# Combine weights of a mixture-of-experts layer: spread over partitions by DMA and multiplied in SBUF, in place of a selection matmul

## The diff under test

The fp32 combine weights (not split) are transposed along with the split ones and kept in 16 rows at partitions 32 to 47 of an SBUF tile (`cf`). For each pair of experts two DMAs on the SyncE queue each copy one 2 KB row of it to 64 partitions (`cb`), 128 KB per DMA, 16 DMAs per batch, 128 in all. The tiles `cb` are single buffered: the spread of the next batch is issued once the units of the running batch have been through VectorE. VectorE multiplies `cb` by silu in SBUF while it waits for h3, and then does the bias-add-and-multiply from PSUM. The selection matmul, its 512 KB of constants and their conversion are gone. `cT` is still made, for the expert biases.

```diff
-        sel = sb("sel", [P, (NP - 1) * P], F32R)
+        cb = [kmf[:, 8 + i, :].bitcast(F32) for i in range(NP - 1)]
+        cf = [ptf[2 * E:3 * E, 12 + i, :] for i in range(2)]
...
+            def spread_c(b, parity, first, after_last):
+
+                for p in range(first, after_last):
+                    if isinstance(b, int) and b == 0:
+                        sp.wait_ge(c_kept, 1)
+                    elif p == 1 or p > 3:
+
+                        sp.wait_ge(h_done, (b - 1) * NP + (max(p, 3) + 1))
+                    for e in range(2):
+                        own = cf[parity][2 * (p - 1) + e:2 * (p - 1) + e + 1, :]
+                        sp.dma_start(cb[p - 1][INTER * e:INTER * (e + 1), :],
+                                     own.unsqueeze(1).broadcast_to([1, INTER, T])).then_inc(cb_in[p - 1], 16)
+
+            def batch_transfers(b, parity):
+
+                if not (isinstance(b, int) and (b == 0 or b == LAST)):
+                    load_xf(b + 1, 1 - parity)
+                if not (isinstance(b, int) and b == LAST):
+                    spread_c(b + 1, 1 - parity, 1, 8)
+                if not (isinstance(b, int) and b == 0):
+                    store_out(b - 1)
+                if not (isinstance(b, int) and b == LAST):
+                    spread_c(b + 1, 1 - parity, 8, NP)
...
-                last = three_pass(ps_h3[par], w13_hi[:, 1, p, :], w13_lo[:, 1, p, :], xs_hi, xs_lo)
-                if p >= 1:
-                    if p == 1:
-                        pe.wait_ge(cT_ready, b + 1)
-                    last = nc.tensor.matmul(ps_c[par][:, :], sel[:, P * (p - 1):P * p], cT[b_parity(b, par, p)],
-                                            start=True, stop=True)
-                last.then_inc(h3_ready, 1)
+                three_pass(ps_h3[par], w13_hi[:, 1, p, :], w13_lo[:, 1, p, :], xs_hi, xs_lo).then_inc(h3_ready, 1)
...
+                nc.scalar.activation(cf[parity], ps_m[2 * E:3 * E, :], ACT.Identity).then_inc(c_kept, 1)
                 nc.scalar.activation(cT[parity], ps_m[:, :], ACT.Identity).then_inc(cT_ready, 1)
...
+                nc.vector.tensor_copy(comb[:, :, 2 * E:3 * E], c).then_inc(combine_ready, 1)
...
                 dve.wait_ge(silu_done, q + 1)
+                gate = silu[p % 3]
+                if p >= 1:
+                    dve.wait_ge(cb_in[p - 1], b * 32 + 32)
+                    gate = gated[p % 3]
+                    nc.vector.tensor_tensor(gate, cb[p - 1], silu[p % 3], ALU.mult).then_inc(gated_done, 1)
+                    dve.wait_ge(gated_done, b * (NP - 1) + p)
                 dve.wait_ge(h3_ready, q + 1)
...
-                nc.vector.scalar_tensor_tensor(gated[p % 3], ps_h3[par], b13c[:, 1, p:p + 1], silu[p % 3],
-                                               ALU.add, ALU.mult).then_inc(gated_done, 1)
-                dve.wait_ge(gated_done, b * (NP - 1) + p)
-                nc.vector.tensor_tensor(hbuf[p % 3], ps_c[par][:, :], gated[p % 3], ALU.mult).then_inc(h_done, 1)
+                nc.vector.scalar_tensor_tensor(hbuf[p % 3], ps_h3[par], b13c[:, 1, p:p + 1], gate, ALU.add, ALU.mult
+                                               ).then_inc(h_done, 1)
```

More of the change, by code:

```diff
@@ L97, in use_number @@
     return b * len(USES) + (after_first - len(USES) + USES.index(name))
-IDENT, MASK, SEL, TRI, REV = 0, P, 2 * P, 2 * P + (NP - 1) * P, 2 * P + (NP - 1) * P + EG * EG
+IDENT, MASK, TRI, REV = 0, P, 2 * P, 2 * P + EG * EG
 ONES = REV + E
@@ L128, in shape_constants @@
     c[:, MASK:MASK + P] = np.where(allowed, 0.0, MASKED)
[L129 to L132, removed]
     c[:, TRI:TRI + EG * EG] = (np.arange(EG)[None, :] < np.arange(EG)[:, None]).astype(np.float32).reshape(1, -1)
@@ L232, in block_kernel @@
         ps_h3 = [ps_a[1][:, 512 * i:512 * i + 512] for i in range(2)]
-        ps_c = ps_b
         first_banks = [ps_m[:, :], ps_a[0][:, 0:512], ps_a[1][:, 0:512], ps_o[:, :]]
@@ L266, in block_kernel @@
         xf_in = [sem("xf_in0"), sem("xf_in1")]
+        c_kept = sem("c_kept")
+        cb_in = [sem(f"cb_in{p}") for p in range(1, NP)]
         wait_carrier = [sem("wait_carrier_dve"), sem("wait_carrier_pool")]
@@ L368, in _ @@
             save_xf(B - 2, use_number(LAST, "xfT"))
-            load_xf(2, 0)
+            def spread_c(b, parity, first, after_last):
[17 more added lines that the diff above has]
+                    spread_c(b + 1, 1 - parity, 8, NP)
+            spread_c(0, 0, 1, NP)
+            for b in range(2):
+                batch_transfers(b, b % 2)
             save_xf(LAST, use_number(B, "xfT"))
@@ L373, in _ @@
             with sp.Fori(0, B // 2 - 2) as i:
[L374 to L381, removed]
+                batch_transfers(i * 2 + 2, 0)
+                batch_transfers(i * 2 + 3, 1)
+            for b in range(B - 2, B):
+                batch_transfers(b, b % 2)
+            store_out(LAST)
             sp.wait_ge(stored, 16 * B + 1)
@@ L629, in down @@
                 if p == 1:
+                    pe.wait_ge(cT_ready, b + 1)
                     c = cT[b_parity(b, par, p)]
@@ L644, in c_transposes @@
             def c_transposes(b):
-                pe.wait_ge(combine_ready, b + 1)
+                pe.wait_ge(combine_ready, b * 2 + 2)
                 for t in range(NT):
@@ L765, in split_experts @@
                         nc.scalar.activation(dst, src, ACT.Identity).then_inc(weights_hi, 1)
-                    nc.scalar.activation(sel[:, :], cst[:, SEL:TRI], ACT.Identity).then_inc(weights_hi, 1)
                 dst, _, src = third(part)
@@ L965, in split_experts @@
             def split_experts(part):
-                dve.wait_ge(weights_hi, 4 + part)
+                dve.wait_ge(weights_hi, 3 + part)
                 if part == 0:
```

## The computation

```python
weights, idx = _gate(xf, gate_w, gate_b)            # two experts of 16 per token
combine = (one_hot(idx, E) * weights[..., None]).sum(1)      # [tokens, 16]
h1 = einsum('td,edi->tei', xf, We1) + be1
h3 = einsum('td,edi->tei', xf, We3) + be3
h  = silu(h1) * h3
yo = einsum('tei,eid->ted', h, We2) + be2
y  = einsum('te,ted->td', combine, yo)
z  = silu(xf @ ws1 + bs1) * (xf @ ws3 + bs3) @ ws2 + bs2
return y + z                                        # then LayerNorm and the residual
```

## Where the time went without the edit

| what | before |
|---|---|
| time, median of 3 runs (lowest to highest) | 656.36 us (651.88 to 657.89) |
| the profiled execution: its own time, and its span | 655.15 us, 653.3 us |
| mean granted TensorE clock | 0.952 |
| TensorE busy | 596.8 us (91%) |
| VectorE busy | 474.3 us (73%) |
| ScalarE busy | 361.6 us (55%) |
| GpSimd busy | 305.6 us (47%) |
| DMA: packets, bytes, mean rate | 20,717, 28.35 MB, 43 GB/s |

### Profiler output for the unedited kernel

How to read it: one execution, slowest core, us unless ns; L and a number is a source line. 1 busy time by engine, 2 the same in 40 slices (tenths; PEclk the granted TensorE clock), 3 DMA queues, 4 the chain that set the end, 5 groups by cost and what they waited for, 6 DMA issues and landing times.

```text
span 653.3 us, 12439 instructions
## 1 busy us (share of the span) xinstructions
PE 596.8 (91%) x3688; PEld 389.6 (60%) x3688; DVE 474.3 (73%) x949; ACT 361.6 (55%) x641; POOL 305.6 (47%) x449
## 2 busy tenths in 40 slices
PE   2589999999999999999999999878998879999993
PEld 2355556556556656656656656445876557787772
DVE  3685666886876867877876778894687986767764
ACT  2056666666556656666666666544456345555451
POOL 5713534534633632642642543442474435656553
PEclk9678999999989989999999999969999999999997
DMA  8320210220220210221221223000102011011001
GB/s 270 86 42 15 51 34 16 53 64 15 51 63 5 57 34 32 50 43 36 48 44 36 48 44 102 2 29 4 34 1 81 0 49 49 2 48 48 16 0 33
DMA packets 20717, 28.35 MB, mean 43 GB/s; under 512 B 4272, under 2 KB 9040, under 8 KB 20560
## 3 DMA queue, kind: packets, MB, share of 16 engines
q1 hardware_dynamic: 20688, 28.00, 17.6%
HBM read 9.11 MB, written 6.29 MB: 24 GB/s over the span
## 4 chain that ended last, share of the span: by engine, by line
PE 69%; DVE 13%; POOL 5%; issue 5%; ACT 4%; DMA 1%; SPq 1%; POOLq 0%; ACTq 0%; DVEq 0%
PE ps_b L470 13%; PE ps_o L486 12%; PE ps_a L437 10%; PE ps_a L440 4%; PE ps_a L397 4%; DVE negmax L934 4%; PE ps_a L399 4%; PE ps_a L398 4%; PE ps_m L496 2%; POOL km L1371 2%; DVE after L901 2%; PE ps_o L397 2%; PE ps_o L398 2%; PE ps_o L399 2%; POOL rstd L1251 2%
## 5 line engine op out<-in xcount | busy, mean ns | idle before, releaser
L747 ACT ACTIVATE pt<-ps_b 128x512 f32<-128x512 f32 (+1 forms) x352 | 191.5, 558 | 129.7 <-PE ps_b L470 125.7
L934 DVE TENSOR_REDUCE negmax<-ps_a 128x2 f32<-128x1024 f32 (+2 forms) x192 | 196.9, 1040 | 49.1 <-PE ps_a L440 47.1
L470 PE MATMUL ps_b<-qd,km 104*128 104x256 f32 (+3 forms) x512 | 169.5, 391 | 5.4 <-ACT pt L747 4.3
L1371 POOL TENSOR_TENSOR km<-pt,km 128x512 fp32r<-128x512 f32 x72 | 92.9, 1291 | 91.8 <-ACT km L838 90.8
L470 PEld LDWEIGHTS ps_b<-qd,km 104*128 104x128 f32 x512 | 86.2, 197 | 75.8 <-ACT pt L747 36.9
L437 PE MATMUL ps_a<-km,qd 96*128 96x512 f32 (+1 forms) x352 | 116.2, 405 | 10.6 <-DMA km<-qk_split 7.4
L1274 POOL TENSOR_SCALAR_AFFINE_SELECT pt<-pt 64x512 f32<-64x512 f32 x128 | 88.4, 690 | 76.5 <-ACT pt L747 56.7
L486 PE MATMUL ps_o<-pt,vaug 128*32 128x512 f32 (+3 forms) x1024 | 100.9, 470 | 0.9 <-POOL pt L1279 0.9
L831 ACT ACTIVATE pt<-ps_a,b13c 128x512 f32<-128x512 f32 x72 | 49.4, 688 | 63.1 <-PE ps_a L399 62.2
L1168 DVE SCALAR_TENSOR_TENSOR pt<-ps_a,b13c,pt 128x512 f32<-128x512 f32 x64 | 47.8, 747 | 35.8 <-PE ps_b L615 31.1
L437 PEld LDWEIGHTS ps_a<-km,qd 96*128 96x128 f32 x352 | 64.1, 201 | 15.8 <-issue 7.5
(11 more groups left out here) (151 smaller groups left out, 863.4 us busy)
## 6 DMA issues: line engine op xcount, KB each, us to landing
qd<-qk_split SPq DMA_DIRECT2D x32, 128.0 KB
km<-qk_split SPq DMA_DIRECT2D x128, 32.0 KB
qd<-qk_split SPq DMA_DIRECT2D x32, 64.0 KB
km<-qk_split SPq DMA_DIRECT2D x128, 16.0 KB
xfT_kept<-xfs_hi SPq DMA_DIRECT2D x8, 256.0 KB, 2.1
xfT_kept<-xfs_lo SPq DMA_DIRECT2D x8, 256.0 KB, 2.2
xfT_hi<-xfT_kept SPq DMA_DIRECT2D x8, 256.0 KB, 3.1
xfT_lo<-xfT_kept SPq DMA_DIRECT2D x8, 256.0 KB, 3.3
```

Of the source, the lines that this page charges most:

```text
L470: last = nc.tensor.matmul(bank[:, i * width:i * width + width], km[0:ROWS_SHIFTED, g, j, P * k:P * k + P], qd[0:ROWS_SHIFTED, g, 0:width], ...
L747: nc.scalar.activation(pt[:, k, heads[0]:heads[0] + len(heads), T - width:T], src, ACT.Exp).then_inc(exps_done, 1)
L934: nc.vector.tensor_reduce(negmax[:, g % 2, t, heads[0]:heads[0] + len(heads)], src, AX.X, ALU.max, negate=True).then_inc(maxes_done, 1)
L1371: nc.gpsimd.tensor_tensor(h_lo[p % 3], hbuf[p % 3], h_hi[p % 3].bitcast(F32), ALU.subtract).then_inc(h_split, 1)
```

## A guess before measuring

The prediction took the DMA engines' spreads to bound the expert stage: start at 449 us, 128 x 5.0 = 640 us, some 14 us of tail, 1103 us, with 2 us between span and time 1105 us; range 980 to 1280.

## Timing with the edit

Run time went up by 54.2%.

| | before | after |
|---|---|---|
| time, median (lowest to highest) | 654.38 us (651.88 to 657.89) | 1008.08 us (1005.07 to 1009.52) |
| ratio, 95% interval | | 1.542 (1.536 to 1.548), slower |
| profiled execution: time, span | 655.15 us, 653.3 us | 1009.52 us, 1007.7 us |
| TensorE busy, share | 596.8 us, 91% | 692.5 us, 69% |
| VectorE busy, share | 474.3 us, 73% | 478.9 us, 48% |

A forecast was written before the change was run, and what follows sets the result against it.

The forecast's parts named there:

- the slow bound: Expert stage: one source partition serves at the rate of a single DMA engine, 20.8 GB/s, so a spread needs 6.3 us.
- The price of a spread: Expert stage: each DMA spreading one row over 64 partitions, 131 KB, was estimated to take 5.0 us.
- the 640 us of the forecast: Expert stage: 128 spreads at 5.0 us each, the time the stage runs at the DMA engines' pace.
- Start and tail: Expert stage: it begins at 449 us, and some 14 us remain from the last selection matmul to the end.
- The DMA engines working without a break: Expert stage: spread weights single buffered, seven pairs queued ahead, issues of 0.7 us fit, so DMA engines never pause.
- The removed matmuls at 14.9 us: Expert stage: TensorE sets the pace, so the 64 selection matmuls removed are worth 0.233 us each, 14.9 us together.
- VectorE's work only moved: Expert stage: VectorE keeps two operations per pair, one of them moved ahead of the wait for h3.
- if the spreads hid: Expert stage: repeated reads not slowed, spreads hidden behind the batch before, kernel takes 641 us; faster was given 0.17.

## Afterwards

### Why the prediction was right, and which steps of it missed

**Direction, cause and size held.** The forecast was 1105 us, with 980 to 1280 us as range, because 128 DMAs that each read one 2 KB row 64 times out of one partition would set the pace. The kernel took 1008.08 us against 654.38 us, and every us of the loss lies in the expert stage. The main cause is the rate at which SBUF gives out the data of one small group of neighbouring partitions: while the spreads under way read the same four partitions, one of 131,072 bytes left every 4.81 us, 27.2 GB/s for all 16 DMA engines together, and VectorE waited 357.1 us for spreads. With the same DMAs reading 64 different partitions the kernel took 662.25 us. With four source partitions it took 1147.49 us where they were neighbours (32 to 35) and 666.78 us where they lay 16 apart, which shows that neighbours share the narrow place. Half the bytes with the same 128 DMAs gave 716.60 us. The Trainium skill, page "SBUF — State Buffer", section "Door 1: The DMA port swizzle", puts partitions 0 to 3 and 32 to 35 on one port, with 27.6 GB/s measured for 0 to 3; the trace agrees, with 27.2 GB/s from one partition at a time and 25.0 GB/s from 32 to 35, a tenth lower.

**How near the price came was in part luck.** The forecast had no row of such a read. It took 5.0 us per spread between two bounds, 1.75 us (eight engines at the slowed rate of another copy) and 6.3 us (one partition that serves at the rate of one DMA engine, 20.8 GB/s), which would have given about 690 and 1270 us. The reason behind the slow bound was not what the runs show: the limit belongs to four neighbouring partitions together and not to one partition or one engine.

**The price of a spread was 5.0 us and measured 4.21 us on average.** Within a group of four spreads, which read the same four partitions, the spacing is 4.81 us, but the last of each group was issued after 1.7 to 4.1 us. The end of each group overlapped the start of the next, which reads other partitions: the rate stood at 25 to 30 GB/s and rose to 42 to 61 GB/s once per group, and with every spread reading partitions 32 to 35 it stayed near 25 GB/s without such peaks. 127 spacings of 4.21 us are 535 us, 105 us less than the 640 us of the forecast.

**Start and tail partly cancelled this.** The spreads began at 446.4 us instead of 449. Behind the last issue came 26.7 us instead of 14, as the last spread took about 12 us to land. That is 10 us more than forecast, and together with the spacing it makes 95 of the 97 us to the forecast.

**The DMA engines working without a break: nearly.** Their share was 0.82 to 0.91 up to the last issue. The forecast took it that seven pairs of spreads are queued ahead. The queue let in only three or four spreads at a time, and an issue took 4.77 us instead of 0.7. The loads of the token tiles stood behind them, and TensorE waited 75.9 us for these.

**The removed matmuls at 14.9 us, with VectorE's work only moved: this step missed.** The forecast said that if the spreads hid, 641 us would remain. With 64 source partitions no product waited for a spread, and yet the kernel took 662.25 us, ratio 1.016 to before. The product with the spread weights had read one factor from PSUM and now reads both from SBUF. Beside GpSimd's making of the low part, which reads SBUF too, 14 of the 64 products took 1.03 to 1.79 us instead of 0.69 us, and delayed what TensorE waits for. With that factor taken from PSUM again, and all DMAs in place, every product took 0.66 to 0.69 us and the time was 651.47 us, ratio 0.994 (0.990 to 0.998). The Trainium skill, page "SBUF — State Buffer", section "Who interferes with whom", says that a VectorE instruction with two SBUF inputs contends with a GpSimd instruction that reads SBUF; the trace agrees, with 1.78 us against 0.67 us for a start 0.05 us behind GpSimd's. The second operand in SBUF is worth 11 us by the times and 14 us by the ratios.

**Why not even then 14.9 us came back: open in part.** Only about 4 us did. The forecast read that TensorE sets the pace from one window, 540 to 565 us, and counted all 64 matmuls by it. From 515 to 540 us TensorE was busy for only 18.00 of 25 us, and VectorE for 20.98. The second and the third batch, where TensorE wasn't the limit, took 26.3 and 31.9 us before and 26.3 and 32.7 us without their 16 matmuls, so the 3.7 us that these are worth at 0.233 us each did not come back. In the steady batches 0.7 us came back of 1.9 us (21.5 us instead of 22.2), and there the cause stays open. The change also adds a copy of 0.59 us on ScalarE and one of 0.19 us on VectorE per batch, and the unit has become shorter against the chain of silu, high part and low part. With the order of high part and silu exchanged the kernel took 705.25 us, but 57 of the 64 products then ran into GpSimd's operation, so this leaves it open whether the chain is the cause.

### What to carry to other kernels

A row that is spread over partitions by DMA out of SBUF costs its written bytes at the reading rate of one group of neighbouring partitions, 25 to 27 GB/s here with 4 or with 16 DMA engines at work. Multiply that out against the time of the stage it is to hide in. If a DMA is to do it, lay copies of the source in distant partitions: 32, 48, 64 and 80 were run together (666.78 us), other distances weren't. A matmul that makes such a spread costs at most its step in the stream (0.23 us here), not its duration of 0.39 us, and nothing where TensorE isn't the limit; it leaves the result in PSUM, where VectorE reads it without disturbing GpSimd. When an operand moves from PSUM to SBUF, look at what GpSimd does at that moment, not only at the duration of the instruction alone.

### What the runs showed of the hardware that was not expected

- The wait for room in the queue shows as the duration of the issuing instruction on SyncE: 4.66 us at the median with one source partition, 0.60 us with 64. It doesn't show as a wait for a semaphore, and loads of other tiles behind it are held up too.
- About four DMA engines (share 0.24) reading partitions 32 to 35 got 25.0 GB/s together, all 16 (share 0.87) reading one partition at a time got 27.2 GB/s; with four distant partitions it was at least 90 GB/s.
- Consecutive DMAs of one queue that read different groups of partitions overlap: at such a change the rate rose from 25 to 30 GB/s to 42 to 61 GB/s for a slice or two of 2.85 us.
- A product of two SBUF operands that starts while GpSimd's operation of 1.28 us runs ends 0.55 us after it, whether it started 0.05 or 0.8 us behind it, so it takes up to 1.78 us instead of 0.68 us. With 64 source partitions GpSimd's operation too went up to 1.94 us, against 1.34 us with the operand in PSUM. With the order on ScalarE exchanged 57 of 64 products ran into GpSimd's operation.
- While TensorE waited for spreads its granted clock was 0.63 on average after 446 us, that is often the lower level of 1.2 GHz instead of 2.4 GHz, against 0.99 before. It had idle time enough there, and the chain that ended last runs through the issuing of the spreads, so the lower clock isn't what set the time.
